# Another order of VectorE's, ScalarE's and GpSimd's instructions in the two-layer phase with left, right and self linears

**Trace summary.** The page is one execution under the profiler, slowest core; times in us unless marked ns, Lnnn a source line. Parts: engine busy times, 40 slices in busy tenths (PEclk is TensorE's granted clock), DMA queues, the critical chain, the costliest instruction groups (busy, mean ns, idle before and its releaser), DMA issues. The chain is left out here.

```text
span 3297.7 us, 77984 instructions
## 1 busy us (share of the span) xinstructions
PE 3110.7 (94%) x25664; PEld 2872.3 (87%) x25664; DVE 2463.0 (75%) x5042; ACT 1646.1 (50%) x5686; POOL 1059.4 (32%) x1103
## 2 busy tenths in 40 slices
PE   7999999978999999999997999999999969999998
PEld 6999999967888888888886999999999968999997
DVE  6888888866778778778874666666766747878886
ACT  5777877762322323322323333333333327888887
POOL 3333333322333334334331222221122223444442
PEclk9999999988999999999998999999999989999999
DMA  3111111111110111011002111111111111111110
GB/s 119 43 42 45 45 38 45 40 47 68 37 38 27 37 38 35 29 38 38 27 30 69 39 48 48 48 48 48 48 48 48 40 41 41 56 51 49 51 56 31
DMA packets 145229, 149.19 MB, mean 45 GB/s; under 512 B 9744, under 2 KB 142736, under 8 KB 145168
## 3 DMA queue, kind: packets, MB, share of 16 engines
q1 hardware_dynamic: 145168, 148.42, 14.5%
HBM read 98.05 MB, written 50.33 MB: 45 GB/s over the span
## 5 line engine op out<-in xcount | busy, mean ns | idle before, releaser
L766 ACT ACTIVATE l_probs<-l_s,l_s_shift 128x128 f32<-128x128 f32 x1536 | 593.9, 397 | 7.3 <-DVE l_s_shift L915 7.1
L773 ACT ACTIVATE l_probsT<-l_back 128x512 f32<-128x512 f32 x384 | 217.0, 599 | 174.3 <-PE l_back L610 174.3
L766 ACT ACTIVATION_READ_ACCUMULATOR l_probs<-l_s,l_s_shift 128x1 f32 x1536 | 301.6, 196 | 0.0
L906 DVE TENSOR_TENSOR l_s<-l_SO,l_bias 128x1536 f32<-128x1536 f32 x128 | 224.8, 1756 | 51.7 <-PE l_SO L601 39.4
L1636 POOL TENSOR_SCALAR l_second_t<-l_second_t 128x768 f32<-128x768 f32 x62 | 173.4, 2798 | 221.4 <-DVE l_second_t L1596 221.4
L911 DVE TENSOR_REDUCE l_s_max<-l_s 128x12 f32<-128x1536 f32 x128 | 223.1, 1743 | 2.3
L1438 ACT ACTIVATE l_second_hs<-l_second_ring,l_second_diag_r 128x384 f32<-128x384 f32 x64 | 37.2, 581 | 369.3 <-PE l_second_ring L113 369.3
L610 PE MATMUL l_back<-ident,l_probs 128*128 128x128 f32 x1536 | 214.7, 277 | 6.5 <-ACT l_probsT L773 4.1
L610 PEld LDWEIGHTS l_back<-ident,l_probs 128*128 128x128 f32 x1536 | 181.2, 142 | 15.5 <-issue 6.6
L111 PE MATMUL l_front<-l_hT_hi,l_wq_hi 128*128 128x256 f32 x576 | 176.5, 306 | 3.6 <-DVE l_hT_lo L885 3.6
L1625 POOL TENSOR_SCALAR_AFFINE_SELECT l_first_w<-l_first_adjT 128x256 f32<-128x256 f32 x32 | 13.6, 425 | 494.6 <-DMA l_first_adjT<-in_adjT 494.6
(11 more groups left out here) (280 smaller groups left out, 10984.2 us busy)
## 6 DMA issues: line engine op xcount, KB each, us to landing
x_mid<-x SPq DMA_DIRECT2D x96, 384.0 KB, 2.5
x<-x_mid SPq DMA_DIRECT2D x96, 384.0 KB, 3.3
x<-in_x SPq DMA_DIRECT2D x32, 384.0 KB, 3.3
out<-x SPq DMA_DIRECT2D x32, 384.0 KB, 2.5
l_adj<-in_adj SPq DMA_DIRECT2D x64, 128.0 KB, 2.9
l_first_adj<-in_adj SPq DMA_DIRECT2D x64, 128.0 KB, 2.4
l_second_adj<-in_adj SPq DMA_DIRECT2D x64, 128.0 KB, 2.1
l_first_adjT<-in_adjT SPq DMA_DIRECT2D x32, 128.0 KB, 2.5
```

Of the source, the lines that this page charges most:

```text
L766: ins = nc.scalar.activation(probs[:, g, r, c, :], s[:, g, r, c, :], ACT.Exp, bias=s_shift[:, g, r, c:c + 1], accum_out=s_sum[:, g, c, r:r ...
L773: nc.scalar.activation(probsT[:, g, c].rearrange("p r k -> p (r k)"), back[slot][:, :], ACT.Copy).then_inc(back_free[slot].sem, 1)
L906: nc.vector.tensor_tensor(s[:, g], S, b[:, None, None, :].to_broadcast([P, R, C, P]), ALU.add).then_inc(s_taken.sem, 1)
```

**Starting point.**

| what | value |
|---|---|
| time, median of 3 runs | 3297.96 us (3296.66 to 3299.84) |
| profiled execution: its time, its span | 3299.45 us, 3297.7 us |
| TensorE, VectorE, ScalarE, GpSimd busy, whole span | 94%, 75%, 50%, 32% |
| stretch 1000 to 1250 us (inside the phase): TensorE busy | 236.60 us of 250 |
| the same stretch: VectorE, ScalarE, GpSimd busy | 200.18, 74.58, 94.72 us |
| stretch 1250 to 1500 us: TensorE, VectorE busy | 234.78, 199.94 us of 250 |
| granted TensorE clock in both stretches | 1.00 |
| stretch 1800 to 2600 us (inside the third phase): TensorE busy | 799.99 us of 800 |

**Task.**

```python
def layer(h, params):
    wl, b_l, ws, b_s, wr, b_r, g, beta = params
    u = jnp.einsum('bid,bjd->bij', h, h) / temper
    a = jax.nn.softmax(u, axis=-1)
    delta = a * adjacency_matrix
    attn = delta / (jnp.sum(delta, axis=-1, keepdims=True) + 1e-10)
    hl = h @ wl.T + b_l
    hs = h @ ws.T + b_s
    hr = h @ wr.T + b_r
    diag_a = jnp.diagonal(attn, axis1=1, axis2=2)
    ctx = (jnp.einsum('bij,bjd->bid', attn * upper, hl) + diag_a[..., None] * hs
           + jnp.einsum('bij,bjd->bid', attn * lower, hr))
    mean = ctx.mean(-1, keepdims=True)
    var = ctx.var(-1, keepdims=True)
    o = (ctx - mean) / jnp.sqrt(var + LN_EPS) * g + beta
    return (jax.nn.relu(o), None)
```

**Patch.** Helpers are cut in two so that their halves can be placed apart; what each instruction computes stays as it was. The cycle's lists of VectorE, ScalarE and GpSimd are put in another order.

```diff
     def dve_moments(self, dve, k, parity):
+        self.dve_stats(dve, k, parity)
+        self.dve_aggregate(dve, k)
...
     def dve_shift(self, dve, k):
+        self.dve_row_max(dve, k)
+        self.dve_negate(dve, k)
...
     def dve_delta(self, dve, k, parity):
+        self.dve_edges(dve, k, parity)
+        self.dve_diagonal(dve, k)
...
     def dve_context(self, dve, k, g):
+        self.dve_scale_context(dve, k, g)
+        self.dve_stats(dve, k, g)
+        self.dve_aggregate(dve, k, g)
...
     def pool_self(self, pool, k):
+        self.pool_self_bias(pool, k)
+        for g in range(G):
+            self.pool_add_self(pool, k, g)
...
     def final(self, engine, ops, k):
+        self.final_relu(engine, ops, k)
+        self.final_add(engine, ops, k)
...
                 A.act_self(act, k + 1, 0)
                 B.act_exps(act, k)
-                A.act_self(act, k + 1, 1)
                 if more:
                     norm.act_rstd(act, k + 2)
+                A.act_self(act, k + 1, 1)
                 B.act_self(act, k, 0)
...
             def body_1(k, parity, more, late):
-                A.dve_delta(dve, k + 1, 1 - parity)
+                A.dve_edges(dve, k + 1, 1 - parity)
                 A.dve_side(dve, k + 1, 0, 1)
+                A.dve_diagonal(dve, k + 1)
                 if late:
                     B.dve_normalise(dve, k - 1)
+                A.dve_side(dve, k + 1, 1, 0)
+                B.dve_row_max(dve, k)
                 B.dve_low_h(dve, k)
-                A.dve_side(dve, k + 1, 1, 0)
-                B.dve_shift(dve, k)
+                B.dve_negate(dve, k)
                 A.dve_triangles(dve, k + 1)
                 A.dve_side(dve, k + 1, 1, 1)
+                B.dve_edges(dve, k, parity)
+                B.dve_diagonal(dve, k)
                 if more:
-                    norm.dve_moments(dve, k + 2, parity)
-                B.dve_delta(dve, k, parity)
+                    norm.dve_stats(dve, k + 2, parity)
+                A.dve_scale_context(dve, k + 1, 0)
+                B.dve_side(dve, k, 0, 0)
+                if more:
+                    norm.dve_aggregate(dve, k + 2)
+                B.dve_side(dve, k, 0, 1)
+                A.dve_stats(dve, k + 1, 0)
                 if more:
                     norm.dve_xhat(dve, k + 2)
-                B.dve_side(dve, k, 0, 0)
-                A.dve_context(dve, k + 1, 0)
-                B.dve_side(dve, k, 0, 1)
-                A.dve_context(dve, k + 1, 1)
+                B.dve_side(dve, k, 1, 0)
+                A.dve_scale_context(dve, k + 1, 1)
+                A.dve_stats(dve, k + 1, 1)
+                A.dve_aggregate(dve, k + 1, 0)
+                B.dve_side(dve, k, 1, 1)
+                A.dve_aggregate(dve, k + 1, 1)
+                B.dve_triangles(dve, k)
                 A.dve_normalise(dve, k + 1)
-                B.dve_side(dve, k, 1, 0)
-                B.dve_triangles(dve, k)
-                B.dve_side(dve, k, 1, 1)
-                B.dve_context(dve, k, 0)
+                B.dve_scale_context(dve, k, 0)
                 if more:
                     A.dve_low_h(dve, k + 2)
-                    A.dve_shift(dve, k + 2)
-                B.dve_context(dve, k, 1)
+                B.dve_stats(dve, k, 0)
+                if more:
+                    A.dve_row_max(dve, k + 2)
+                B.dve_aggregate(dve, k, 0)
+                B.dve_scale_context(dve, k, 1)
+                B.dve_stats(dve, k, 1)
+                if more:
+                    A.dve_negate(dve, k + 2)
+                B.dve_aggregate(dve, k, 1)
                 if more:
                     A.dve_side(dve, k + 2, 0, 0)
...
+            def body_1(k, late):
+                A.pool_self_bias(pool, k + 1)
+                A.pool_add_self(pool, k + 1, 0)
+                if late:
+                    B.final_relu(pool, nc.gpsimd, k - 1)
+                A.pool_add_self(pool, k + 1, 1)
+                B.pool_self_bias(pool, k)
+                B.pool_add_self(pool, k, 0)
+                if late:
+                    B.final_add(pool, nc.gpsimd, k - 1)
+                B.pool_add_self(pool, k, 1)
```

More of the change, by code:

```diff
@@ L318, in dve_moments, with dve_stats @@
     def dve_moments(self, dve, k, parity):
+        self.dve_stats(dve, k, parity)
+        self.dve_aggregate(dve, k)
+    def dve_stats(self, dve, k, parity):
         nc = self.nc
@@ L323, in dve_moments, with dve_aggregate @@
             nc.vector.bn_stats(self.stats[:, g, :], self.x.graph(k, g)).then_inc(self.stats_done.sem, 1)
+    def dve_aggregate(self, dve, k):
+        nc = self.nc
         for g in range(G):
@@ L1477, in dve_shift, with dve_row_max @@
     def dve_shift(self, dve, k):
+        self.dve_row_max(dve, k)
+        self.dve_negate(dve, k)
+    def dve_row_max(self, dve, k):
         nc = self.nc
@@ L1482, in dve_shift, with dve_negate @@
                                 AX.X, ALU.max).then_inc(self.max_done.sem, 1)
+    def dve_negate(self, dve, k):
+        nc = self.nc
         dve.wait_ge(self.max_done.sem, at(self.max_done, k, 1))
@@ L1487, in dve_delta, with dve_edges @@
     def dve_delta(self, dve, k, parity):
+        self.dve_edges(dve, k, parity)
+        self.dve_diagonal(dve, k)
+    def dve_edges(self, dve, k, parity):
         nc = self.nc
@@ L1495, in dve_delta, with dve_diagonal @@
                                            accum_out=self.sum_d[:, g:g + 1]).then_inc(self.E_ready.sem, 1)
+    def dve_diagonal(self, dve, k):
+        nc = self.nc
         dve.wait_ge(self.E_ready.sem, at(self.E_ready, k, G))
@@ L1551, in dve_context, with dve_scale_context @@
     def dve_context(self, dve, k, g):
+        self.dve_scale_context(dve, k, g)
+        self.dve_stats(dve, k, g)
+        self.dve_aggregate(dve, k, g)
+    def dve_scale_context(self, dve, k, g):
         nc = self.nc
@@ L1566, in dve_context, with dve_stats, dve_aggregate @@
         ins.then_inc(self.ctx_free.sem, 1)
+    def dve_stats(self, dve, k, g):
+        nc = self.nc
         dve.wait_ge(self.ctx_free.sem, at(self.ctx_free, k, g + 1))
         nc.vector.bn_stats(self.stats[:, g, :], self.c[:, g, :]).then_inc(self.stats_done.sem, 1)
+    def dve_aggregate(self, dve, k, g):
+        nc = self.nc
         dve.wait_ge(self.stats_done.sem, at(self.stats_done, k, g + 1))
@@ L1602, in pool_self, with pool_self_bias @@
     def pool_self(self, pool, k):
+        self.pool_self_bias(pool, k)
+        for g in range(G):
+            self.pool_add_self(pool, k, g)
+    def pool_self_bias(self, pool, k):
         nc = self.nc
@@ L1609, in pool_self, with pool_add_self @@
                                     ALU.mult, ALU.add).then_inc(self.self_bias_ready.sem, 1)
[L1610 to L1616, removed]
+    def pool_add_self(self, pool, k, g):
+        n = 4 + 3 * g
+        pool.wait_ge(self.self_bias_ready.sem, at(self.self_bias_ready, k, g + 1))
+        pool.wait_ge(self.free[n % 2].sem, at(self.free[n % 2], k, n // 2 + 1))
+        self.nc.gpsimd.tensor_tensor(self.self_[:, g, :], self.self_[:, g, :], self.self_bias[:, g, :], ALU.add
+                                     ).then_inc(self.self_ready.sem, 1)
     def pool_w(self, pool, k, parity):
@@ L1632, in final, with final_relu @@
     def final(self, engine, ops, k):
+        self.final_relu(engine, ops, k)
+        self.final_add(engine, ops, k)
+    def final_relu(self, engine, ops, k):
         engine.wait_ge(self.t_ready.sem, at(self.t_ready, k, G))
@@ L1636, in final, with final_add @@
         ops.tensor_scalar(self.t[:, :, :], self.t[:, :, :], 0.0, 0.0, ALU.max, ALU.add).then_inc(self.relu_done.sem, 1)
+    def final_add(self, engine, ops, k):
         engine.wait_ge(self.relu_done.sem, at(self.relu_done, k, 1))
@@ L2006, in _ @@
                 constants.wait(pool)
+            def body_1(k, late):
[9 more added lines that the diff above has]
+                B.pool_add_self(pool, k, 1)
             def body(k, parity, more, late):
                 if kind == 1:
[L2010 to L2014, removed]
+                    body_1(k, late)
+                    return
+                if more:
+                    A.pool_w(pool, k + 2, parity)
+                B.pool_w(pool, k + 1, 1 - parity)
                 if late:
                     B.final(pool, nc.gpsimd, k - 1)
-                if kind == 1:
-                    B.pool_self(pool, k)
             body(0, 0, True, False)
```

**Estimate beforehand.** TensorE was taken to bound the phase. Removing 1.5 to 1.7 us of its wait in each of 31 cycles, 46 to 52 us in all, gave 3249 us, 8 times in 10 between 3242 and 3270.

**After the run.** The kernel now needs 1.6% less time.

| kernel | time, median | ratio to before, 95% interval |
|---|---|---|
| before | 3298.9 us (3296.66 to 3299.85, 4 runs) | |
| after | 3244.7 us (3243.96 to 3245.42, 4 runs) | 0.9837 (0.9823 to 0.9852) |

The change makes the kernel 54.2 us faster, 1.6%. In the profiled executions the span fell from 3297.7 to 3243.6 us.

A forecast was written before the change was run, and what follows sets the result against it.

The forecast's parts named there:

- where the time is: TensorE's only wait in the cycle, 1.7 us before A's graph 1 context, is all that reordering other engines can give.
- The size of one term: The wait for A's scaled graph 0 context: 1.5 to 1.7 us a cycle would go, 46 to 52 us in all.
- what stands ahead of the scaling: On VectorE, xhat (1.47 us), B's left copy (0.54 us) and the input's aggregations (about 0.5 us) go behind the scaling.
- a wait at B's ring: Way to a slower kernel: later xhat, aggregations and self copy cause 2.0 us of TensorE waits a cycle, 3307 us; slower 0.04.
- just ahead of TensorE: VectorE's scaling of graph 0's context would start at 1311.6 to 1311.9, end at 1312.2 to 1312.5; TensorE ready at 1312.55.
- VectorE at about 85%: VectorE, busy 200 us of 250 before the change, would be at about 85% after it.
- the room of what moves later: A's graph 1 self copy waits on ScalarE till near 1314, GpSimd adds by about 1316; A's bank not wanted again.

**Why the prediction was right, and what it left out.**

The prediction was 3249 us, between 3242 and 3270; the time is 3244.7 us.

**The main cause.** TensorE bounds this phase, and once a cycle it stood waiting until VectorE had scaled the context of A's graph 0 out of the shared bank: 48.8 us in 30 waits in the profile of before. After the change the whole stretch from 900 to 1600 us has no wait of TensorE, and it was busy 250 us of 250 where it was busy 236.60. The new order of VectorE brings this scaling, and with it B's copies out of its ring, ahead of xhat (the input's normalising) and of A's normalising, which TensorE wants only later. That VectorE's order is the cause is shown from both sides. With VectorE's new list alone, and ScalarE and GpSimd as before, the kernel took 3243.36 us. With the scaling and the statistics that read it put back behind xhat and B's copies in the new list it took 3338.93 us, and the wait was back with 2.4 us a cycle.

**Right: where the time is.** I said that the wait for the scaled context is the only one of TensorE in the cycle, and that its removal is all that an order of the other engines can give. Inside the phase no wait is left, and the gain is that wait and what stopping costs.

**The size of one term: too small.** I priced the wait with its idle time, 1.5 to 1.7 us a cycle and 46 to 52 us in all, and called 52 us the most that there is. Measured from A's first context to its last it was 57.7 us, 1.86 us a cycle on 31 cycles, although the profile has one wait fewer than the 31 that I counted. What I put at nothing is the price of stopping, about 0.25 us a stop. From the start of the last matmul ahead to the start of the one behind 2.03 us passed, of which the profile called 1.70 idle, where 0.18 is the undisturbed step, and the pair of matmuls behind the stop took 0.75 us to the next one's start and not 0.65. Of the 57.7 us, 3.6 us were lost again at the end of the phase and behind it. That the total of 54.2 us came out near the forecast owes something to this: two terms that I did not have go opposite ways.

**One step was too narrow: what stands ahead of the scaling.** I argued as if it were enough to put the scaling ahead of xhat and of B's left copy (the copy of B's left linear out of its ring). I named a wait at B's ring only as the way to a slower kernel, and only for work that the change moves back. The run with the scaling of graph 0's context, its statistics and its aggregation moved up in the old list, and nothing else, took 3324.69 us, 0.8% slower than before. TensorE no longer waited for the context and waited 2.2 us for B's left copy of graph 0, behind these three (1.48 us) and an xhat of 2.36 us instead of 1.47. The single wait hid two more deadlines, that is, times at which TensorE wants a result of VectorE: B's left copy of graph 0 and that of graph 1. In the kernel before, TensorE wanted their banks in the first and third row here, and the second is the copy of graph 1:

```profile
1315.35 0.63 PE L111 MATMUL l_second_ring<-l_ws_hi,l_second_hT_hi 128*128 128x384 f32 x1
...
1319.66 0.55 DVE L1515 TENSOR_TENSOR l_second_hl<-l_second_ring,g_l_bl 128x384 f32<-128x384 f32 x1
1320.55 0.34 PE L111 MATMUL l_second_ring<-l_ws_hi,l_second_hT_hi 128*128 128x384 f32 x1
```

The copies ended at 1313.67 and 1320.21, in time. Without the wait they are wanted 1.9 us sooner, by estimate near 1313.4 and 1318.6, and neither would be in time where it stood. With xhat moved behind the scaling and both copies of graph 0 the kernel took 3258.46 us, and with A's normalising moved behind the copies of graph 1 too, 3249.25 us. The change meets all three deadlines. I had not checked that, so this step came out right for the change by luck and is wrong as an account of it.

**Another step: the scaling "just ahead of TensorE".** I put its start 0.6 to 0.9 us behind the complete context, and so its end 0.05 to 0.35 us ahead of TensorE. It starts 0.04 us behind the complete context and ends 0.76 us ahead. The term that I left out is B's two delta instructions, 0.91 us each before beside GpSimd's work and 0.28 us after, 1.26 us in all. This is margin and hardly any gain: with two blocks moved in VectorE's old list they took 0.87 and 0.90 us, the scaling ended 0.05 us ahead of TensorE, and 48.7 us of the gain were there. Nor are short delta instructions enough: with the new orders on ScalarE and GpSimd and the old one on VectorE they took 0.29 us, and the kernel 3309.45 us.

**"VectorE at about 85%": too high.** It is busy 198.82 us of 250, 80%. The work of a cycle is not a constant here, as an instruction's time depends on what GpSimd does beside it: with the same new list on VectorE and the old ones of ScalarE and GpSimd it was 205.69 us, 82%.

**Right: the room of what moves later.** xhat, the aggregations and the self copy of A's graph 1 come later and no wait of TensorE answers to it. The new orders of ScalarE and GpSimd give nothing that can be measured: 3243.36 us without them, 3244.7 us with them. Without VectorE's new list they cost 0.3%.

**What to carry to other kernels.**

An engine's list of waits shows the first deadline that is missed, and the wait itself keeps the next ones from showing. Before an instruction is moved ahead, write down when the bounding engine will want each of the next results once that wait is gone, and move what it doesn't want (here xhat and a normalisation) behind all of them. The context block alone, moved ahead of xhat, made this kernel 0.8% slower; xhat and the normalising, moved back, made it 1.5% faster.

**What the runs showed of the hardware.**

**VectorE and GpSimd side by side.** The two instructions of A's normalising took 0.87 us together in the kernel with xhat behind both copies, GpSimd idle, and 2.76 us in the kernel with VectorE's old list and the new ones of ScalarE and GpSimd. There two GpSimd instructions ran beside them, from 1319.32 to 1320.33 and from 1320.28 to 1322.23, and they ended at 1320.54 and 1322.45, 0.21 and 0.22 us after these. The two instructions of xhat, of the same shape, took 2.36 us with the scaled context first in the old list, and ended 0.21 us after GpSimd's final sum (1326.77 against 1326.56) and 0.21 us after the first of its bias instructions (1327.44 against 1327.23). The Trainium skill, in "SBUF — State Buffer", section "SBUF: two separate sides", says that GpSimd and a VectorE instruction that runs in a two-port mode or has two inputs in SBUF arbitrate for a shared pair of ports as an exclusive lock, where the one that starts first keeps it for the whole instruction. These two stretches agree with that. Another does not agree in full. In the kernel before, GpSimd ran these two instructions

```profile
1308.82 1.01 POOL L1615 TENSOR_TENSOR l_first_hs<-l_first_hs,l_first_hs_bias 128x384 f32<-128x384 f32 x1 [5.14 <-ACT l_first_hs L1438]
1309.80 2.81 POOL L1636 TENSOR_SCALAR l_second_t<-l_second_t 128x768 f32<-128x768 f32 x1
```

while VectorE's two delta instructions took 0.99 and 0.90 us. The first ended at 1309.98, 0.15 us after the first GpSimd instruction. The second ended at 1310.81, long before the GpSimd instruction beside it (1312.61), and the two products with the identity that follow it took 0.29 us each, as they do elsewhere (285 ns in the mean of 900 to 1600 us). The measured times stand, though the profile's spans on GpSimd are rough; why these instructions were spared is open.

**The clock behind a short wait.** With a stop of 1.7 us in each cycle the granted clock stayed at 1.00 from 1000 to 1250 us. With 2.2 us (the scaled context first, in the old list) it fell at two places of that stretch, to 0.76 and 0.70 in the mean of 5 us, and with 2.4 us (the scaled context put back) at three places, to 0.73, 0.67 and 0.66. Behind most stops of the same length it did not fall. Where it did, matmuls started every 0.32 us and not every 0.18 for about 3 us. A cycle with 2.45 us of waiting cost 3.13 us more than one without. By estimate about 0.25 us of the difference is the price of stopping, which leaves 0.4 us. Worked out from the three means of 5 us, the drops lost 4.7 us in about eight cycles, 0.6 us a cycle, so the clock is large enough to account for it.
